# Memory attention: the top-k mask moved to GpSimd, the softmax sum taken by TensorE, the output product one batch later

### Which function is being tuned?

```python
# x: (32, 100, 256), K_mem = V_mem = ctx_2048: (32, 1444, 256), clip_k = 54, all float32
Q = (layernorm(x) @ W_qkv.T)[..., :256]
scores = coef * jnp.einsum('bsd,bnd->bsn', Q, K_mem)          # (32, 100, 1444)
scores = scores - jnp.max(scores, axis=-1, keepdims=True)
thr = jax.lax.top_k(scores, clip_k)[0][..., -1:]
scores = jnp.where(scores < thr, -jnp.inf, scores)
att = jax.nn.softmax(scores, axis=-1)
out = jnp.einsum('bsn,bnd->bsd', att, V_mem)
x = x + out @ W_o.T
```

### What was edited?

The comparison with the threshold and the product with the exponentials move from VectorE (one instruction) to GpSimd (two, with a BF16 mask between them). The row sum leaves VectorE: each context tile gets a 257th column of ones, so the mix's last column is the sum, and the reciprocal is taken ahead of the residual. In the mix, the transposed weights become the loaded operand (100 columns) and the context the moving one (257 columns), where before the context was loaded and the weights moved. The mixed result (100 x 256) is then transposed (two transposes, a ScalarE copy) and multiplied with the output matrix in the next batch's turn, inside the context's transposes. VectorE's search for batch b now waits until the weights of b-1 are made, because both use `top`.

```diff
+    DW = D + 1
+    C = [g.sb(f"ctx{u}", [P, CHUNKS, DW]) for u in range(CS)]
+    keep = g.sb("kept", [S, L], BF16)
+    osb = g.sb("mixed", [S, D])
-    y = ov[0:S, D:2 * D]
+    y, total, turned_mix = ov[0:S, 0:D], ov[0:S, D:DW], ov[:, DW + 1:DW + 1 + KC * S]
...
@@ gpsimd
+            def weights(b, u):
+                pool.wait_ge(thr_ready, b + 1)
+                pool.wait_ge(kept, b + CS)
+                stand_alone(pool, g.passed)
+                pool.tensor_scalar(keep[:], sc[u][:], top[:, CLIP_K - 1:CLIP_K], None, ALU.is_ge).then_inc(kept, 1)
+                pool.wait_ge(exp_done, b + 1)
+                pool.wait_ge(kept, b + CS + 1)
+                pool.tensor_tensor(att[:], keep[:], att[:], ALU.mult).then_inc(att_ready, 1)
+            for u in range(CS):
+                pool.memset(C[u][:, :, D:DW], 1.0).then_inc(kept, 1)
...
@@ tensor
+            def turn_context(b, i, u, finish=None):
                 pe.wait_ge(c_in[u], (i + 1) * 32)
                 for n in range(TT):
                     r = n % 2
+                    if finish is not None and n == 2:
+                        turn_mix(finish)
+                    if finish is not None and n == 4:
+                        project(finish)
...
-                pe.wait_ge(y_done, b + 1)
+                pe.wait_ge(y_done, b * 2 + 1)
+                for j in range(CHUNKS):
+                    last = pe.matmul(ov[0:S, 0:DW], attT[0:WIDTH[j], j, :], C[u][0:WIDTH[j], j, :],
+                                     start=(j == 0), stop=(j == CHUNKS - 1))
+                last.then_inc(pv_full, 1)
+            def turn_mix(b):
+                pe.wait_ge(oT_ready, b * 2 + 1)
                 for k in range(KC):
-                    for j in range(CHUNKS):
-                        last = pe.matmul(ov[:, k * P:k * P + S], C[u][0:WIDTH[j], j, k * P:(k + 1) * P], attT[0:WIDTH[j], j, :],
-                                         start=(j == 0), stop=(j == CHUNKS - 1))
-                last.then_inc(pv_full, 1)
-                pe.wait_ge(oT_ready, b + 1)
+                    last = pe.transpose(turned_mix[:, k * S:(k + 1) * S], osb[:, k * P:(k + 1) * P], t["ident"][0:S, 0:S])
+                last.then_inc(ot_full, 1)
+            def project(b):
+                pe.wait_ge(oT_ready, b * 2 + 2)
                 for k in range(KC):
                     last = pe.matmul(y, oT[:, k, :], t["o0T"][:, k, :], start=(k == 0), stop=(k == KC - 1))
                 last.then_inc(y_full, 1)
             def turn(b, i, u):
-                turn_context(b + 1, i + (u + 2) // CS, (u + 2) % CS)
+                turn_context(b + 1, i + (u + 2) // CS, (u + 2) % CS, None if first else b - 2)
                 turn_weights(b - 1, u)
...
@@ scalar
+                    if finish is not None and n == 3:
+                        copy_turned_mix(finish)
...
-                act.activation(oT[:], ov[:, 0:KC * P].rearrange("p (k s) -> p k s", k=KC)[:, :, 0:S], ACT.Copy).then_inc(oT_ready, 1)
+                act.activation(osb[:], y, ACT.Copy).then_inc(oT_ready, 1)
+            def copy_turned_mix(b):
+                act.wait_ge(ot_full, b + 1)
+                act.activation(oT[:], turned_mix.rearrange("p (k s) -> p k s", k=KC), ACT.Copy).then_inc(oT_ready, 1)
...
@@ vector, choose(b)
                 ch.link(dve.tensor_reduce(eighth[:], cand[:, :, 7], AX.X, ALU.max))
                 row = cand[:].rearrange("s n e -> s (n e)")
+                dve.wait_ge(att_ready, b + 2)
+                stand_alone(dve, g.passed)
                 search(row, row, negate_max)
...
-                dve.wait_ge(exp_done, b + 1)
-                dve.scalar_tensor_tensor(out=att[:], in0=sc[u][:], scalar=top[:, CLIP_K - 1:CLIP_K], in1=att[:],
-                                         op0=ALU.is_ge, op1=ALU.mult, accum_out=esum[:]).then_inc(att_ready, 1)
-                dve.wait_ge(att_ready, b + 3)
-                ch.link(dve.reciprocal(rinv[u][:], esum[:]))
+                dve.sem_inc(thr_ready, 1)
             def residual(b, u):
                 dve.wait_ge(y_full, b + 1)
+                dve.reciprocal(rinv[u][:], total).then_inc(y_done, 1)
+                dve.wait_ge(y_done, b * 2 + 2)
+                stand_alone(dve, g.passed)
                 dve.scalar_tensor_tensor(out=t["X"][:, b, :], in0=y, scalar=rinv[u][:, 0:1], in1=t["X"][:, b, :],
                                          op0=ALU.mult, op1=ALU.add).then_inc(y_done, 1)
...
-                    choose(b, u, lambda: residual(b - 1, 1 - u))
+                    choose(b, u, lambda: residual(b - 2, u))
```

More of the change, by code:

```diff
@@ L353, in load_context @@
 def load_context(eng, tile, ctx, b, sem):
-    eng.dma_start(tile[:, 0:RUN, :], ctx[b, 0:RUN * P, :].rearrange("(p j) d -> p j d", p=P)).then_inc(sem, 16)
-    eng.dma_start(tile[0:REST, RUN, :], ctx[b, RUN * P:L, :]).then_inc(sem, 16)
+    eng.dma_start(tile[:, 0:RUN, 0:D], ctx[b, 0:RUN * P, :].rearrange("(p j) d -> p j d", p=P)).then_inc(sem, 16)
+    eng.dma_start(tile[0:REST, RUN, 0:D], ctx[b, RUN * P:L, :]).then_inc(sem, 16)
 def memory_attention(g, t, w):
@@ L365, in memory_attention @@
     ctx, mask = w["ctx_2048"], w["mask_BxSxS2_ff0"]
-    C = [g.sb(f"ctx{u}", [P, CHUNKS, D]) for u in range(CS)]
+    DW = D + 1
+    C = [g.sb(f"ctx{u}", [P, CHUNKS, DW]) for u in range(CS)]
     CT = g.sb("ctxT", [P, KC, L])
@@ L381, in memory_attention @@
     nmax = g.sb("nmax", [S, 1])
-    esum = g.sb("esum", [S, 1])
     rinv = [g.sb(f"rinv{u}", [S, 1]) for u in range(2)]
@@ L399, in memory_attention @@
     y_full, y_done = g.sem("y_full"), g.sem("y_done")
+    ot_full, thr_ready, kept = (
+        g.sem(n) for n in ("mix_turned", "thr_ready", "kept_done"))
     cand_done, short_ready, short_full = g.sem("cand_done"), g.sem("short_ready"), g.sem("short_full")
@@ L430, in copy_queries @@
                 pool.tensor_copy(qb[u][:], t["QT"][:, :, bass.ds((i * 2 + u) * S, S)]).then_inc(qb_full, 1)
+            def weights(b, u):
[8 more added lines that the diff above has]
+                pool.memset(C[u][:, :, D:DW], 1.0).then_inc(kept, 1)
             for u in range(2):
                 copy_queries(0, u)
-            with pool.Fori(1, PAIRS) as i:
-                for u in range(2):
-                    pool.wait_ge(s_full, i * 2 + u - 1)
-                    copy_queries(i, u)
+            for u in range(2):
+                weights(u, u)
+                pool.wait_ge(s_full, u + 1)
+                copy_queries(1, u)
+            with pool.Fori(1, PAIRS - 1) as i:
+                for u in range(2):
+                    weights(i * 2 + u, u)
+                    pool.wait_ge(s_full, i * 2 + u + 1)
+                    copy_queries(i + 1, u)
+            for u in range(2):
+                weights(B - 2 + u, u)
         @block.tensor
@@ L444, in short_rows @@
                 pe.matmul(short_sum, short[:], t["ones"][0:S, 0:1], start=True, stop=True).then_inc(short_full, 1)
-            def turn_context(b, i, u):
+            def turn_context(b, i, u, finish=None):
                 pe.wait_ge(c_in[u], (i + 1) * 32)
@@ L493, in mix, with turn @@
                 last.then_inc(y_full, 1)
-            def turn(b, i, u):
-                turn_context(b + 1, i + (u + 2) // CS, (u + 2) % CS)
+            def turn(b, i, u, first=False):
+                turn_context(b + 1, i + (u + 2) // CS, (u + 2) % CS, None if first else b - 2)
                 turn_weights(b - 1, u)
@@ L510, in _ @@
             short_rows(0)
-            with pe.Fori(0, B // CS - 1) as i:
+            pe.wait_ge(kept, CS)
+            for u in range(CS):
+                turn(1 + u, 0, u, u == 0)
+            with pe.Fori(1, B // CS - 1) as i:
                 for u in range(CS):
@@ L516, in _ @@
                 turn(LAST * CS + 1 + u, LAST, u)
+            turn_mix(B - 3)
+            project(B - 3)
             turn_weights(B - 2, CS - 2)
@@ L519, in _, with copy_context @@
             short_rows(B - 1)
+            turn_mix(B - 2)
+            project(B - 2)
             turn_weights(B - 1, CS - 1)
             mix(B - 1, CS - 1)
+            turn_mix(B - 1)
+            project(B - 1)
         @block.scalar
         def _(act):
-            def copy_context(b):
+            def copy_context(b, finish=None):
                 for n in range(TT):
                     r = n % 2
+                    if finish is not None and n == 3:
+                        copy_turned_mix(finish)
                     act.wait_ge(tr_full[r], b * (TT // 2) + n // 2 + 1)
@@ L564, in _, with turn @@
             act.sem_inc(att_ready, 2)
-            def turn(b, i, u):
-                copy_context(b + 1)
+            def turn(b, i, u, first=False):
+                copy_context(b + 1, None if first else b - 2)
                 copy_weights(b - 1, 1 - u)
@@ L579, in _ @@
             look(0, 0, 0)
-            with act.Fori(0, PAIRS - 1) as i:
+            for n in range(2):
+                turn(1 + n, n, 1 - n, n == 0)
+            with act.Fori(1, PAIRS - 1) as i:
```

(10 more changed lines are left out.)

### What does the profiler show before the change?

How to read it: one execution, slowest core, us unless ns; L and a number is a source line. 1 busy time by engine, 2 the same in 40 slices (tenths; PEclk the granted TensorE clock), 3 DMA queues, 4 the chain that set the end, 5 groups by cost and what they waited for, 6 DMA issues and landing times. The chain is left out here.

```text
span 3521.0 us, 83809 instructions
## 1 busy us (share of the span) xinstructions
PE 3051.8 (87%) x30125; PEld 2078.9 (59%) x30125; DVE 2005.4 (57%) x5791; ACT 1753.2 (50%) x2779; POOL 615.7 (17%) x661
## 2 busy tenths in 40 slices
PE   4789788967999964999999999999999999999527
PEld 3566566654666642566666666666666666666314
DVE  3577877761434340656565655565555556556366
ACT  2444344422334332465555656565656565555438
POOL 0000000000000015323231313232222323231000
PEclk6999899967999986999999999999999999999769
DMA  2423223301001112655455545554555555454211
GB/s 59 135 96 114 93 93 99 111 7 51 24 29 30 30 53 57 128 106 121 94 116 102 119 99 118 102 120 100 114 106 102 120 102 118 94 119 85 58 38 38
DMA packets 108429, 307.97 MB, mean 87 GB/s; under 512 B 32252, under 2 KB 65032, under 8 KB 96904
## 3 DMA queue, kind: packets, MB, share of 16 engines
q1 hardware_dynamic: 108168, 303.96, 37.0%
HBM read 142.22 MB, written 19.66 MB: 46 GB/s over the span
## 5 line engine op out<-in xcount | busy, mean ns | idle before, releaser
L1581 DVE TENSOR_REDUCE block_max<-front 100x1 f32<-100x512 f32 (+1 forms) x1536 | 940.2, 653 | 806.7 <-PE front L1343 806.3
L1499 ACT ACTIVATE probs<-hs 128x800 f32<-128x800 f32 (+1 forms) x768 | 618.9, 835 | 116.1 <-PE hs L1379 114.2
L1343 PE MATMUL front<-k_stack,hq_stack 96*100 96x512 bf16 (+1 forms) x1536 | 520.3, 382 | 40.2 <-DMA k_stack<-k_stack 23.9
L1379 PEld LDWEIGHTS hs<-hq_stack,k_stack 99*128 99x128 bf16 x6144 | 361.5, 99 | 128.4 <-issue 39.2
L1558 POOL TENSOR_TENSOR k_rest<-k_rest,k_parts 128x512 f32<-128x512 f32 (+1 forms) x192 | 211.3, 1101 | 1287.0 <-ACT k_parts L1480 1280.2
L1379 PE MATMUL hs<-hq_stack,k_stack 99*128 99x100 bf16 x6144 | 406.7, 208 | 31.6 <-issue 30.0
L1331 PE MATMUL front<-wvT,hctxT 128*128 128x256 f32 x1536 | 382.1, 392 | 4.3 <-ACT k_rest L1478 3.3
L1326 PE MATMUL front<-hctxT,wkT 128*128 128x512 f32 (+1 forms) x768 | 353.9, 584 | 2.0 <-ACT hctxT L1467 0.8
L1395 PE MATMUL hacc<-probs,values 128*17 128x100 f32 x12288 | 348.3, 251 | 6.8 <-ACT probs L1499 6.1
L1395 PEld LDWEIGHTS hacc<-probs,values 128*17 128x17 f32 x12288 | 247.8, 97 | 156.0 <-issue 131.3
L1484 ACT ACTIVATE values<-front 128x512 f32<-128x512 f32 x192 | 114.6, 597 | 420.0 <-PE front L1331 420.0
(11 more groups left out here) (269 smaller groups left out, 3558.7 us busy)
## 6 DMA issues: line engine op xcount, KB each, us to landing
k_stack<-k_parts SPq DMA_DIRECT2D x1536, 45.1 KB, 2.1
k_stack<-k_stack SPq DMA_DIRECT2D x64, 722.0 KB, 5.5
ctx<-in_ctx_dram SPq DMA_DIRECT2D x32, 1408.0 KB
hctx<-in_ctx_dram SPq DMA_DIRECT2D x32, 1408.0 KB
k_stack<-k_stack SPq DMA_DIRECT2D x64, 361.0 KB, 8.5
mask<-in_mask_BxSxS_ff_dram SPq DMA_DIRECT2D x32, 564.1 KB
q_stacks<-q_stackT SPq DMA_DIRECT2D x32, 300.0 KB, 2.6
hq_stack<-q_stacks SPq DMA_DIRECT2D x64, 150.0 KB, 2.6
```

What stands on the lines that cost most here:

```text
L1343: last = pe.matmul(r[0:S, 0:m], QS[u][0:STACK, h, :], KS[u][0:STACK, h, c:c + m], start=True, stop=not masked)
L1379: last = pe.matmul(dst, KSF[u][:, c:c + P], QS[u][:, f * HH + h, :], start=True, stop=not masked)
L1499: act.activation(pr[v % PRS][0:WIDTH[j], :, :], sc[v % 2][0:WIDTH[j], :, 0:HQ * S], ACT.Exp).then_inc(e_done, 1)
L1581: dve.tensor_reduce(bmax[:, h, n:n + 1], r[0:S, 0:BLOCKS[n][1]], AX.X, ALU.max).then_inc(free[i % RING], 1)
```

### How fast was the old version?

| | before |
|---|---|
| device time, median of 3 runs | 3515.42 us (3513.57 to 3520.74) |
| the profiled execution: its time, its span | 3522.79 us, 3521.0 us |
| mean granted TensorE clock | 0.934 |
| PE busy over the span | 3051.8 us (87%) |
| DVE busy | 2005.4 us (57%) |
| ACT busy | 1753.2 us (50%) |
| POOL (GpSimd) busy | 615.7 us (17%) |
| mix products (L487), first to last start | 138.8 to 765.4 us |
| PE, DVE, ACT, POOL busy in 560 to 620 us | 53.15, 47.31, 29.00, 1.07 us |

### What happened to the run time?

The edit cost 5.8% of the run time.

The change made the kernel slower: 3723.41 us (median of 4 runs, 3716.76 to 3724.78) against 3518.08 us for the kernel before in the same comparison, a ratio of 1.0579 with a 95% interval of 1.0557 to 1.0601. The prediction was 3507 us. The kernel before ran seven more times beside the experiments, with a median of 3516.14 us (3502.90 to 3522.24); the experiments are compared with that.

A forecast was written before the change was run, and what follows sets the result against it. Two almost equal strands bound the block, VectorE about 19.1 us a batch and TensorE about 18; a new loop of 18.8 us would gain 9 to 16 us in all, the drain returning some 4: 3507 us, range 3482 to 3548.

The forecast's parts named there:

- The bound of the kernel before: Two almost equal strands in the 32-batch block: a VectorE period of about 19.1 us, TensorE's own work about 18.
- The new loop: Weights transposed 1.6 us, scores 4.9, mix 5.4, count and threshold 1.5, GpSimd 5.1, handovers 0.3: 18.8 us a batch.
- The sizes in that loop: GpSimd's comparison 1.7 us and product 3.2, about 5.1 with the gap; weights transposed 1.6, scores 4.9, mix 5.4, count 1.5.
- the verdict: Whole kernel: likeliest 3507 us; faster by over 0.2% had chance 0.46, within 0.2% 0.18, slower 0.36.
- The rival of the prediction: GpSimd comparison at 3.2 us, or GpSimd slowed beside VectorE: loop 20.3 us, kernel about 3550; slower overall had chance 0.36.
- The moving context: TensorE's mix as 24 passes of 257 columns instead of 48 of 100: about 5.4 us against 6.0.
- The wait of 0.43 us before the output product: TensorE's wait ahead of the output product, 0.43 us, was claimed to go.
- The parts that the prediction rated as gains: 1.7 us of masking off VectorE, TensorE's mix 5.4 us against 6.0, and the 0.43 us output-product wait gone.

### Why was the prediction wrong?

**The main cause.** The change delays the residual (the half microsecond in which VectorE adds a batch's result to x) by one batch, and VectorE does it behind its search, while the mix of the batch in between needs it to be done. So search and mix, which ran side by side before, now run one after the other: in the batch shown of the kernel after, 10.7 us of search and residual stand in front of 7.2 us of mix, and a batch takes 26.1 us on average instead of 19.2. The kernel before with that one delay, and nothing else of the change, took 3904.74 us instead of 3516.14. The kernel after with the residual put ahead of the search, and nothing else altered, took 3589.66 us instead of 3723.41, which gives back 134 of the 205 us lost. The rest is the slow way through GpSimd: with its mask put back on VectorE as well, the kernel took 3487.13 us. In the kernel before, the mix of batch b-1 also waited for the residual of b-2, but VectorE had done that a whole batch earlier, behind the search of b-1.

**The bound of the kernel before** was read rightly: two strands of almost equal length, VectorE's 19.1 us ahead of TensorE's 18 (measured 19.2 us a batch). With so little slack in either, a new order between them went almost whole into the time.

**The new loop** was said to go from GpSimd's weights through their transposes, the scores and the mix to the count, with VectorE's search beside it and a microsecond shorter. That is the step that failed. The search doesn't run beside the mix but ahead of it, through the residual: 26.1 us a batch, not 18.8. The diff shows it: the mix waits for `y_done`, now two a batch, and the residual's argument is `b - 2` and not `b - 1`. Of the residual the prediction said nothing, neither where it stands now nor which one the mix waits for.

**The sizes in that loop** were wrong too, and would by themselves have turned the verdict. With the residual early, the predicted loop is the real one (the search ended 3.3 us ahead of the mix in the batch shown), and a batch took 21.9 us on average where 18.8 were forecast; the kernel took 3589.66 us. One batch of 22.0 us splits so: GpSimd and the handover 7.1 us where 5.4 were forecast with all handovers, the weights' transposes 2.1 instead of 1.6, the scores 5.6 instead of 4.9, the mix 5.5 instead of 5.4, count and branch 1.7 instead of 1.5. GpSimd's comparison was estimated at 1.7 us from a cast with one operand (611 ns for 512 elements, 1.2 ns each); it took 3.93 us for 1444, 2.7 ns each. It was estimated below the product with two tensor operands, and is slower than that (2.93 us, forecast 3.2). The comparison runs 3.923 to 3.928 us in all 32 batches, the last one, with VectorE idle or at its residual, included, so VectorE beside it isn't the reason. The rival of the prediction, a comparison of 3.2 us, gave a loop of 20.3 us and 3550 us in all; it had the right direction, with a comparison still too short and without the residual. VectorE did comparison, product and sum in one operation of 1.72 us, 1.2 ns for each element. The Trainium skill (GPSIMD Engine Reference, Engine selection) puts operations with one input at roughly line rate and those with two at about half of VectorE's. The cast, at 1.2 ns for each element, and the product, at 2.0 ns, fit that; the comparison with a per-row threshold, at 2.7 ns, doesn't. Whether the threshold, the comparison or the BF16 output makes it slow, no run separates.

**The moving context** was priced rightly: 5.4 us forecast, 5.55 us measured wherever the clock was 1.0, against 6.01 us with the context loaded. In the kernel after most mixes took 7.3 us nonetheless: in the batch shown the clock fell to 0.50 about a microsecond into the mix, behind the wait of 2.45 us for the residual. Of the 28 mixes from the third to the thirtieth, all behind waits of 2.1 to 4.3 us, 9 took 5.6 us all the same. Where the clock fell, a wait was paid twice: the score product took 6.6 us instead of 5.0 in the batch shown, behind a wait of 2.8 us for GpSimd, and in the kernel before with the late residual the old mix took 11.3 us instead of 6.0 behind 9.2 us of waiting. The prediction held all of TensorE's durations at their old clock.

**The wait of 0.43 us before the output product**, which was said to go, is still there, 0.43 us, for the copy of the transposed mix. In the batch shown of the kernel after, the transposes of the context gained a wait of 1.03 us behind those of the mix, where the kernel before had waits of 0.25 and 0.20. Both lie beside GpSimd's work there and cost nothing.

**What each part is worth** shows in the four kernels that have the rest of the change. With the mask on GpSimd the time is 3723 us with the late residual and 3590 with the early one; with the mask on VectorE it is 3737 (one run) and 3487. So moving the mask to GpSimd costs 103 us where the residual is early, and nothing where it is late, because GpSimd's 6.9 us then stand where VectorE's mask and candidates would. And the early residual is worth 134 us in one case and 250 in the other. The parts that the prediction rated as gains (the ones column, the moving context, the output product a batch later) are together a gain; none of them was run alone. With them alone the kernel took 3487.13 us, 0.74% less than before (ratio 0.9926, 0.9897 to 0.9955), and 18.8 us a batch against 19.2. Not all of the 29 us is theirs. The profiled execution of that kernel spans 40.3 us less than the one of the kernel before: 17.0 us in the changed block (from its first context transpose to the next block's first product), 5.0 ahead of it and 19.0 in the cross attention, which no edit touches. So these two traces put the gain of the changed block at about 17 us, 0.5% of the time.

### What carries over to other kernels?

When a step is moved a turn later, list every wait that its result releases and see which turn's instance each one wants, and what stands ahead of it now in its engine's order; a step of half a microsecond behind a search of 10 us is a step of 10 us. In a loop with two strands of equal length, a wait that orders them can cost as much as what overlapped: here 6.9 us a batch, with a mix of 5.6 to 7.3 us. And price an operation on GpSimd only by a row of the same kind of operation: neither the number of operands nor a cast stood in for a comparison here.

### What did the runs show of the hardware?

- GpSimd's comparison of 100 x 1444 float32 with a threshold for each row, BF16 out, took 3.93 us; its product of a BF16 and a float32 tensor of that shape took 2.93 us.
- Behind many waits of TensorE, not all, the granted clock fell to 0.5 for some microseconds: 0.50 over 2.7 us behind a wait of 2.77 us for GpSimd, 0.50 over 4.0 us behind a wait of 6.48 us. The length of the wait alone doesn't tell the cost. The mix with the moving context took 5.55 us with no wait ahead of it; behind waits of 2.1 to 2.7 us it took 5.6 us nine times and 7.3 us seventeen times in one execution; behind 6.48 us it took 8.43, and in the same kernel, in an early batch, 7.35 behind 7.83.
- A faster engine can slow a kernel through that: putting the mask back on VectorE, with the residual late, gave 27.0 us a batch against 26.1. In the batches shown all but the mix took 18.9 us instead of 19.5, and the mix 8.4 instead of 7.2, behind the longer wait and at the lower clock.
